# PSUM evacuations split by time within a turn, and eight identity matmuls a turn, in an attention stage

**Profile.** How to read it: one execution, slowest core, us unless ns; L and a number is a source line. 1 busy time by engine, 2 the same in 40 slices (tenths; PEclk the granted TensorE clock), 3 DMA queues, 4 the chain that set the end, 5 groups by cost and what they waited for, 6 DMA issues and landing times. The chain is left out here.

```text
span 1284.5 us, 22276 instructions
## 1 busy us (share of the span) xinstructions
PE 1035.9 (81%) x7224; PEld 622.9 (48%) x7224; DVE 785.9 (61%) x2361; ACT 554.8 (43%) x1728; POOL 349.8 (27%) x493
## 2 busy tenths in 40 slices
PE   5495867785445579999999999999999999998296
PEld 3373746472111235455545554555555555544164
DVE  5777777575222335677776776767767776764322
ACT  2333242321101036665674664666566556654110
POOL 0000000002116155324532542452353352200024
PEclk9786777777756779898987987988898898966589
DMA  7610003303988410000000000000000000000161
GB/s 244 173 54 0 20 0 91 93 21 113 294 230 216 134 83 7 7 8 10 24 14 0 22 14 0 22 14 22 0 14 22 0 14 22 10 9 9 43 168 43
DMA packets 28527, 73.51 MB, mean 57 GB/s; under 512 B 5653, under 2 KB 17721, under 8 KB 24770
## 3 DMA queue, kind: packets, MB, share of 16 engines
q1 hardware_dynamic: 25410, 64.06, 17.2%
q0 software_dynamic: 3072, 8.90, 2.0%
HBM read 56.68 MB, written 16.82 MB: 57 GB/s over the span
## 5 line engine op out<-in xcount | busy, mean ns | idle before, releaser
L1024 ACT ACTIVATE pc<-bank,nm 128x128 f32<-128x128 f32 x1024 | 294.5, 384 | 143.7 <-DVE nm L1230 143.2
L1230 DVE TENSOR_REDUCE nm<-bank 128x4 f32<-128x512 f32 x256 | 175.8, 687 | 92.7 <-PE bank L1401 90.4
L1375 PE MATMUL bank<-idn,pc 128*128 128x128 f32 x1024 | 193.0, 318 | 33.1 <-DVE pcT L1211 26.4
L1375 PEld LDWEIGHTS bank<-idn,pc 128*128 128x128 f32 x1024 | 124.0, 157 | 181.1 <-issue 110.9
L1401 PE MATMUL bank<-kb,qT 32*128 32x512 f32 x512 | 165.6, 727 | 0.7 <-ACT pc L1024 0.7
L125 POOL TENSOR_SCALAR onehot<-iota_t,idx1f 128x128 bf16<-128x128 f32 x256 | 149.5, 601 | 8.8 <-POOLq L954 4.5
L1225 DVE TENSOR_TENSOR bank<-bank,mk 128x512 f32<-128x512 f32 x128 | 88.8, 694 | 101.3 <-PE bank L1401 98.4
L1387 PE MATMUL bank<-pcT,vv 128*32 128x128 f32 x2048 | 120.9, 312 | 0.4 <-DVE pcT L1211 0.4
L1005 ACT ACTIVATE pcT<-bank 128x512 f32<-128x512 f32 x128 | 77.8, 608 | 73.3 <-PE bank L1375 72.9
L1211 DVE COPY pcT<-bank 128x512 f32<-128x512 f32 x128 | 87.8, 686 | 28.2 <-PE bank L1375 24.5
L896 POOL TENSOR_TENSOR rot<-qk,sinv 128x256 f32<-128x256 f32 x16 | 9.8, 612 | 349.0 <-ACT qk L983 349.0
(11 more groups left out here) (230 smaller groups left out, 1618.0 us busy)
## 6 DMA issues: line engine op xcount, KB each, us to landing
wgu<-in_w_gu SPq DMA_DIRECT2D x16, 1408.0 KB, 31.5
wd<-in_w_d SPq DMA_DIRECT2D x16, 704.0 KB
rows<-zrow SPq DMA_DIRECT2D x20, 257.0 KB
rows<-row SPq DMA_DIRECT2D x16, 160.0 KB, 1.8
xe<-rows SPq DMA_DIRECT2D x8, 258.0 KB, 4.0
X<-in_x SPq DMA_DIRECT2D x4, 512.0 KB, 5.2
shared<-in_ctx SPq DMA_DIRECT2D x4, 512.0 KB, 6.2
cT<-in_ctxT SPq DMA_DIRECT2D x16, 128.0 KB, 2.1
```

What stands on the lines that cost most here:

```text
L1024: last = sc.activation(pr[u % 4][:, h, :], score[u % 4][:, h * P:(h + 1) * P], ACT.Exp, bias=nm[:, u % 4, h:h + 1])
L1230: v.tensor_reduce(nm[:, u % 4, :], sp4, axis=AX.X, op=ALU.max, negate=True).then_inc(s["nm_ready"], 1)
L1375: last = t.transpose(trp[:, h * P:(h + 1) * P], pr[w % 4][:, h, :], idn[:, :])
```

**Old kernel.**

| what | value |
|---|---|
| time, median of 3 | 1284.88 us (1274.99 to 1286.92) |
| profiled execution, time | 1286.38 us |
| profiled execution, span | 1284.5 us |
| mean granted TensorE clock | 0.825 |
| TensorE busy | 1035.9 us (81%) |
| VectorE busy | 785.9 us (61%) |
| ScalarE busy | 554.8 us (43%) |
| copies of `trp` by ScalarE | 128, 608 ns each |
| copies of `trp` by VectorE | 128, 686 ns each |

**Computes.**

```python
scores = einsum('bhqd,bhkd->bhqk', q, k) * inv_sqrt_d
scores = scores + attention_mask
w = softmax(scores, axis=-1)
attn_output = einsum('bhqk,bhkd->bhqd', w, v)
a_scores = einsum('bhqd,bhkd->bhqk', q, a_k) * inv_sqrt_d
a_scores = tanh(gate) * softmax(a_scores, axis=-1)
attn_output = attn_output + einsum('bhqk,bhkd->bhqd', a_scores, a_v)
...
return attn_output @ Wo
```

**Modification.** ScalarE copies `trp` for groups 0 to 4 and 13 to 15 (steps 0 to 7 of a turn by place), VectorE for groups 5 to 12 (steps 8 to 15). TensorE's transposes wait for the copy before they wait for the exponentials; between the two waits two, four and two products of the identity with itself are written to the first 128 columns of `trp` ahead of groups 15, 0 and 1. The transposes that follow overwrite them. The last turn's copies of groups 13 to 15 move to ScalarE as well.

```diff
-                     "sc_ready", "nm_ready", "p_ready", "tr_ready", "evac_main", "evac_ad", "pv_done",
+                     "sc_ready", "nm_ready", "p_ready", "tr_ready", "evac_early", "evac_late", "pv_done",
...
+            LATE = range(5, 13)
+            def evacuations(b, w):
+                return b * 8 + (w + 1 if w < 5 else w - 4 if w in LATE else w - 7)
...
 # ScalarE
                     def evacuate(b, w):
-                        if w < NM:
+                        if w not in LATE:
                             act.wait_ge(s["tr_ready"], b * U + w + 1)
-                            sc.activation(prT[w % 2][:, :, :], trp[:, :], ACT.Copy).then_inc(s["evac_main"], 1)
+                            sc.activation(prT[w % 2][:, :, :], trp[:, :], ACT.Copy).then_inc(s["evac_early"], 1)
...
 # VectorE
                     def evacuate(b, w):
-                        if w >= NM:
+                        if w in LATE:
                             dve.wait_ge(s["tr_ready"], b * U + w + 1)
-                            v.tensor_copy(prT[w % 2][:, :, :], trp[:, :]).then_inc(s["evac_ad"], 1)
+                            v.tensor_copy(prT[w % 2][:, :, :], trp[:, :]).then_inc(s["evac_late"], 1)
...
 # TensorE
+                    def evacuated(b, w):
+                        pe.wait_ge(s["evac_late" if w in LATE else "evac_early"], evacuations(b, w))
+                    WARM = {15: 2, 0: 4, 1: 2}
                     def transposes(b, w, first=False):
+                        if w == 0 and not first:
+                            evacuated(b - 1, U - 1)
+                        if w > 0:
+                            evacuated(b, w - 1)
+                        for _ in range(WARM.get(w, 0)):
+                            t.matmul(trp[:, 0:P], idn[:, :], idn[:, :], start=True, stop=True)
                         pe.wait_ge(s["p_ready"], b * U + w + 1)
-                        if w == 0 and not first:
-                            pe.wait_ge(s["evac_ad"], b * NM)
-                        if 1 <= w <= NM:
-                            pe.wait_ge(s["evac_main"], b * NM + w)
-                        if w > NM:
-                            pe.wait_ge(s["evac_ad"], b * NM + w - NM)
                         for h in range(4):
                             last = t.transpose(trp[:, h * P:(h + 1) * P], pr[w % 4][:, h, :], idn[:, :])
```

More of the change, by code:

```diff
@@ L1039, in _ @@
                         turn(b, b % 2, has1, end1, end2)
-                    outputs(B - 1, 11)
+                    for w in (13, 14, 15):
+                        evacuate(B - 1, w)
+                        if w == 13:
+                            outputs(B - 1, 11)
                     outputs(B - 1, 15)
@@ L1266, in _ @@
                         turn(b, b % 2, 32 * ((b + 1) // 2 + 1), has1, end1, end2)
-                    for w in (13, 14, 15):
-                        evacuate(B - 1, w)
                     outputs(B - 1, 8)
@@ L1378, in values @@
                     def values(b, p, w, first=False):
[L1380 to L1383, removed]
+                        evacuated(b, w)
                         if w % 4 == 0 and not (first and w < 8):
```

**Estimate beforehand.** It took sixteen repeated turns, over half the span, as the bound, with losses counting about fifteen times: 33 us from the clock plus 15 us from the copies, 48 of 1285, gave 1237 us, range 1205 to 1272.

**After the run.** Faster: a run takes 3.9% less time than it did.

The changed kernel took 1230.54 us (median of 10 runs, 1216.75 to 1237.39) against 1277.35 us for the kernel before (median of 10, 1274.83 to 1300.48): 0.9607 of the time, 95% interval 0.9567 to 0.9647. The profiled execution of the changed kernel was a long one, 1248.78 us with a span of 1247.0 us: its first rotation, the mark of a turn, came 10 us later than before (466.13 against 456.14 us), so the two profiles are compared turn by turn, not by span.

A forecast was written before the change was run, and what follows sets the result against it.

The forecast's parts named there:

- the clock in the early steps was the loss: Early part of a turn: granted clock 0.50 for 11 us in a later turn, 1.00 in the quick one.
- the wait makes the clock fall: Before one group of transposes: TensorE waits 1.49 us for VectorE's queued copy, and the clock falls after such waits.
- the eight matmuls hold the clock in three quarters of the turns: Identity matmuls, mostly in waits, keep the clock up: 0.75 x 2.9 x 15 = 33 us, for 1.3 us of TensorE.
- 33 us of the 48: Whole kernel: 33 us from the held clock, 15 us from the moved copies, 48 of 1285 in all.
- The size of the clock's loss, 2.9 us a turn: Each turn: average 45.23 us against a quick one of 42.30 us, the difference put down to TensorE's clock.
- The moved copies' 1.0 us a turn: Copies of steps 0 to 2 to ScalarE: the 1.49 us wait goes, some of a 0.68 us copy returns; 1.0 net.
- The fear that these copies delay VectorE: Slow case: moved copies delay VectorE's late reductions by 0.7, clock falls anyway; about 1315 us, slower by over 1% 0.07.
- a cost of 1.46 put at nearly nothing: Eight identity matmuls: 1.3 us of TensorE a turn, from four transposes at 0.66, mostly in waits.

**Why the prediction was right in its time and wrong in its reason.**

The main cause of the gain is the granted clock of TensorE, and it was kept up by the moved copies, not by the identity matmuls. A turn is one of the sixteen passes of the loop, one batch row in sixteen steps; the figures are means of the same twelve turns of each trace. With the copies moved and no matmuls, the kernel took 1204.98 us, 0.9419 of before, with a clock of 1.00 in all twelve turns. A turn went from 45.23 to 40.28 us; of those 4.95 us, 4.42 are TensorE's busy time for the same 324 records (42.87 to 38.45 us), that is, matmuls at 2.4 GHz that ran at 1.2 GHz for part of each turn before; the rest, 0.5 us, are waits.

Point by point:

- **That the clock in the early steps was the loss: right.** Before, TensorE waited 0.73 us and then 1.49 us in steps 2 and 3 for work in VectorE's queue, was busy 1.79 of 4 us (826.5 to 830.5 us of the trace), and about 2 us later its granted clock was 0.50, for some 10 us. The Trainium skill, "TensorE: Matmul & The Clock Gate", section "HAM oscillation — how this bites in real kernels", describes loops in which the wait between two groups of matmuls makes the next group start at the lower clock. The trace agrees in that the clock fell behind waits, though these were shorter than the 3 to 5 us of that section: before, the mean clock of a turn was 0.85 to 0.96; with the copies moved, and the 1.5 us wait gone, it was 1.00.
- **That the wait makes the clock fall: borne out, but as a matter of degree.** In the emptiest 4 us of a turn TensorE was busy for 1.8 to 2.0 us before, and the clock fell in all twelve turns; for 2.3 to 2.5 us with the matmuls added and the copies left in place, and it fell in four; for 2.7 to 2.8 us with the copies moved and no matmuls, and it fell in none. With only the three copies of steps 0 to 2 moved, six turns at 2.7 to 2.8 us kept the clock and one lost it. What decides such a turn was not tried.
- **That the eight matmuls hold the clock in three quarters of the turns: the step that failed.** It was credited with 33 us of the 48. With the copies moved, the clock holds in all turns with no matmul, so the matmuls are not what holds it there, and they cost 25.6 us (1230.54 against 1204.98). With the copies left in place they did hold it, in eight turns of twelve, but such a turn took 43.3 us, and the whole kernel 0.989 of before.
- **The size of the clock's loss, 2.9 us a turn: too small.** It took the quickest turn, 42.30 us, for one at full clock because one window of 10 us in it read 1.00. That window, 552 to 562 us, holds the waits themselves, 22 to 32 us after the turn's rotation; the window of a later turn that it was set against begins 35 us after its own rotation, behind the waits. At that place the quick turn lost the clock too: it read 0.76 from 560 to 565 us, 0.50 from 563 to 566 us, and 0.96 over the turn. Its loss was only shorter. Turns at full clock, with the copies moved, take 40.3 us.
- **The moved copies' 1.0 us a turn: too small by a factor of five**, since the clock's gain belongs to them. The copies of groups 13 to 15, made in steps 0 to 2, bring most of it: with these alone moved, the kernel took 1242.41 us, with six turns of 40.0 to 40.2 us at a clock of 1.00, five in which VectorE stood for 5.6 to 5.9 us at the head of the loop, and one that lost the clock without that. With the copies of groups 5 to 7 alone moved, the kernel took 1298.19 us, 1.022 of before. The fear that these copies delay VectorE is not what that run mainly shows: its turn grew by 1.1 us, of which 0.8 are TensorE's busy time at the lower clock.
Eight put the transposes behind them off by 2.09 us; busy time rose by 1.92 us a turn (38.45 to 40.37), and of that only 0.46 us came out of waits (1.83 to 1.37 us of idle time a turn). The turn grew by 1.46 us, from 40.28 to 41.74.

So that the forecast of 1237 us came near the measured 1230.54 us is luck, two errors that nearly cancel: a gain of 4.95 us a turn put at about 3.2 and for the most part credited to the wrong half of the change, and a cost of 1.46 put at nearly nothing.

**What to carry to other kernels.**

Where TensorE's clock falls, look first for the wait ahead of the fall and for the engine that could end it sooner: exchanging copies between a busy queue and an idle engine took this kernel to 0.9419 of its time (1204.98 us), and extra matmuls as filler gave 26 us of that back. Filler must not stand behind the wait that it is to fill, and its price is to be read from an instruction of the same kind, not from a transpose of the same shape. Take the full-speed length of a loop turn from a turn whose mean clock is 1.00, not from a window inside it, and compare windows at the same distance from a fixed point of the turn.

**What the hardware showed that was not expected.**

**The clock came back late.** In the kernel with only the copies of groups 13 to 15 moved, TensorE was busy almost without a break after the wait of 3.20 us, and still ran at 0.50 for some 18 us. Windows of it (columns as above):

```profile
712.00:716.00 4.00, 1.07 (x6) 0.74 (x6) 3.66 (x13) 2.75 (x10) 0.00 (x0) 0.71 0.01 2
716.00:720.00 4.00, 4.00 (x19) 1.82 (x18) 2.38 (x8) 1.26 (x5) 0.00 (x0) 0.50 0.00 0
...
728.00:732.00 4.00, 4.00 (x15) 2.11 (x16) 1.72 (x6) 1.41 (x7) 0.00 (x0) 0.50 0.00 0
732.00:736.00 4.00, 4.00 (x25) 2.05 (x26) 3.38 (x13) 2.58 (x7) 0.00 (x0) 0.73 0.00 0
```

It was at 0.50 until about 734 us and at 1.00 from 735, while the projection of step 7 ran (products of 128 x 512). In a turn of the kernel before it also rose at about 842.5 us, as that projection began; in the quick turn of that kernel it was back after some 3 us (563 to 566 us), ahead of the projection. Waits of a few microseconds thus cost stretches of three to twenty at half speed. What let the clock rise was not tried.

**VectorE's stall of 5.7 us at the head of the loop.** It was seen only in the kernel in which VectorE makes five copies a turn, with those of groups 13 to 15 alone moved. The instruction queues of that run, whole span (transfers, MB, share):

```profile
q8 instruction: 23, 0.38, 0.1%
q14 instruction: 47, 0.39, 0.1%
```

In every other kernel here the second of them made 22 transfers, not 47; three of the 47 fall between 704 and 713 us, around the stall at 705.96 to 711.63. That VectorE waited for its own code at the jump back is argued from this, not shown. The Trainium skill, "Runtime: NRT & Kernel Launch", section "Instruction fetch mechanics", says that a taken branch to code outside what is at hand forces a fetch before execution goes on; the transfers beside the stall agree with it, and no run here moved the code alone.
